# Expert mixing on VectorE, all clips on GpSimd, and more PSUM banks for the last rounds of a fused transformer layer

## The chip, the cores and the metric

The kernel runs on one core of a Trainium2 chip. The metric is the device time of one execution in microseconds, the median over several runs. TensorE is called PE here, VectorE DVE, ScalarE ACT, GpSimd POOL and SyncE, which issues nearly all DMAs, SP.

## The reference

For 16 batches of 512 tokens with 128 features, in float32:

```python
xn = layernorm(x)
out = x + attn(xn) + ffn(xn)
# attn (PLAIN): 16 heads of 8
attn = exp(clip(scores - max, -50, 50)); attn / (attn.sum + 1e-6) @ v, then Wout
# ffn (ROPE): rotary q and k, softmax attention, Wo, then
x1 = rmsnorm(xn + sa) * norm1_w
shared = swiglu(x1 @ W_shared_in) @ W_shared_out
g = argmax(softmax(x1 @ Wg + bias)); w = top-2 of softmax(experts of group g) * g_prob
h = swiglu(x1 @ W1_shared)
routed = sum over 8 experts e of (h @ W2_experts[e]) * w[:, e]
ffn = rmsnorm(x1 + shared + routed) * norm2_w
```

The lower clip of the PLAIN weights has to be kept: every weight below exp(-50) is raised to it.

## The kernel before, in words

The order on every engine is written out by hand and is the same for all engines: for `b` from -1 to 18 an **even** and an **odd** step, each of 64 quarters `t` (16 heads by 4 tiles of 128 rows). In the even step PE makes the PLAIN scores of batch `b` and the shifted ROPE scores of batch `b-1`; in the odd step the ROPE scores of `b` and the shifted PLAIN scores of `b`. Per quarter: `score` on PE (L550) into one of three banks `score_ps`, `maximum` on DVE (L857), `shift` on PE (L565) into one of three banks `shift_ps`, `weigh` (exp) on ACT (L693) into `weights`, which holds 8 heads. `score` of quarter t waits for the maximum of quarter t-3 (its bank), `shift` likewise for ACT. Every fourth quarter PE does one `value` (L585), the product with v, into `o_ps`; a group of four heads (a quad) starts with a wait for its weights.

PLAIN weights are clipped in place. POOL clips 12 of the 16 heads (`clip`, L1048, one instruction of 128x2048); DVE clips heads 3, 7, 11 and 15 (L865, two instructions of 128x1024 each), six of the eight in the odd step at t = 17, 18, 33, 34, 49, 50 and two at t = 1, 2 of the next even step. `value` of a PLAIN quad waits for both counters, `clip_pool` and `clip_dve`. Quad q starts at t = 16q+23 of the odd step (quad 3 at t = 7 of the next even step).

The eighth PSUM bank, `side_ps`, takes all other products, the **side jobs**. The tables `EVEN` and `ODD` give the quarter after which PE issues each, `LAG` the batch it belongs to, `AT` the quarter at which other engines handle it. As there is one bank, each job waits until the job before it was read (`side_free`). Lag -2 jobs, in the even step: x1T, gates, then `up0, down0 ... up3, down3` (L644; tanh of up on ACT at L778, two products on DVE at L902 and L908), `shared_out` (L649). In the odd step: `exp0` to `exp7`, each the product of one tile with four experts, 128x512 (L657), with `y_rope` (L614) between exp6 and exp7. POOL's router (L1068 to L1103) makes `gate`, the weight of each expert for each token.

Mixing before: ACT copies the four quarters of an exp bank, scaled by `gate`, to `spread` (L727, 128x128 four times, two at the job's quarter and two at the next, after which the bank is free); POOL adds them with three instructions (L1110, L1113, L1115) into `out_sb`.

Norms: POOL squares (`square_x1`, `square_out`), DVE sums (L884), POOL makes the root (L1032, L1035), ACT scales by it (L737, four of 128x128), POOL multiplies by the norm's weights (L1041) and, for the output, adds the residual (L1159). SP stores and loads in one queue, in program order; each `hold` is a wait.

The last rounds: scores end with b = 15. The odd step of b = 16 has the exp jobs of batch 14 and `y_rope` of batch 15, the even step of b = 17 x1T to `shared_out` of batch 15, its odd step the exp jobs of batch 15, and b = 18 the output norm of batch 15.

```python
def weight_experts(b, n, half):      # ACT
    for e in (2 * half, 2 * half + 1):
        last = act.activation(spread[:, n % 2, e, :], bank(f"exp{n}")[:, 128 * e:128 * e + 128],
                              ACT.Copy, scale=gate[:, n // 2, ...])
```

Of the kernel before, what the change touches and what calls it, by code (L numbers as in the profile page):

```python
# [31 lines left out]
ALU = mybir.AluOpType  # L32
# [3 lines left out]
BF16 = mybir.dt.bfloat16  # L36
# [39 lines left out]
AT = {"merge": 40, "invert": 28, "hi0": 8, "hi1": 11, "mid0": 11, "mid1": 24, "copy1": 18, "copy0": 52, "z": 28,  # L76
      "shares": 36, "top": 27, "square_x1": 47, "scale_x1": 53, "square_out": 5, "scale_out": 16, "stats": 36,
      "moments": 49, "act_x1T": 0, "act_max_rope1": 0, "act_up": 0, "act_max_plain0": 1, "act_v": 1,
      "act_max_plain1": 0, "act_xnT": 1, "act_q_plain": 1, "act_q_plain_2": 3, "act_k_plain": 0,
      "act_k_plain_2": 2, "act_exp": 0, "act_max_rope0": 0, "dve_gates": 0, "dve_up": 2, "dve_down": 1,  # L80
      "dve_y_plain": 1, "dve_shared_out": 0, "dve_q_plain": 2, "dve_k_plain": 1, "dve_y_rope": 3, "dve_job": 1,
      "act_exp_gap": 1}
ORDER = [name for name, _ in EVEN + ODD]
FIRST_LOOP, LAST_LOOP = 3, B - 2
# [7 lines left out]
def side_bank(job):  # L92

    return 0


def side_uses(b, job):

    bank, at = side_bank(job), ORDER.index(job)
    same = [n for n in ORDER if side_bank(n) == bank]  # L100
    before = [n for n in same if ORDER.index(n) < at]
    if not isinstance(b, int):
        head = sum(live(c, LAG[n]) for c in range(-1, FIRST_LOOP) for n in same)
        return (b + (-FIRST_LOOP)) * len(same) + (head + len(before))
    return sum(live(c, LAG[n]) for c in range(-1, b) for n in same) + sum(live(b, LAG[n]) for n in before)
# [43 lines left out]
def layer_kernel(nc, x, wq, wkcT, wk, wvcT, wvp, wvr, wo, w_up, w_out, w2, w_gate, bias, norms, consts, out):  # L149
    ctx = ExitStack()  # L150
    with ctx:
# [84 lines left out]
        spread = sb("spread", [128, 2, 4, 128])  # L236
        two = sb("two", [128, 2, 128])
        one = sb("one", [128, 128])
# [52 lines left out]
        clip_dve = sem("clip_dve")  # L291
# [23 lines left out]
        mixed = sem("mixed")  # L315
        rms_used = [sem("rms_used_x1"), sem("rms_used_out")]
# [3 lines left out]
        side_full = [sem("side_full")]  # L320
        side_free = [sem("side_free")]
# [31 lines left out]
        def full(eng, b, job):  # L353

            eng.wait_ge(side_full[side_bank(job)], side_uses(b, job) + 1)

        def free(job):

            return side_free[side_bank(job)]

        def taken(eng, b, job):

            if live(b, LAG[job]):
                eng.wait_ge(side_free[side_bank(job)], side_uses(b, job) + 1)

        def bank(job):
            return side_ps[:, side_bank(job), :]
# [161 lines left out]
        def _(pe):  # L529
# [39 lines left out]
            def value(b, lag, a, quad, tile):  # L569
# [21 lines left out]
            def side(b, job):  # L591
# [3 lines left out]
                to, at = bank(job), side_bank(job)  # L595
# [88 lines left out]
        def _(act):  # L684
# [11 lines left out]
            def copy_max(b, job):  # L696
                lag, a, gh = LAG[job], int(job[4:-1] == "rope"), int(job[-1])
                if live(b, lag):
                    full(act, b, job)

                    need(act, max_landed[1 - a], cnt(b, lag + a - 1, 64, 32 * (gh + 1)))
                    act.activation(max_rows[:, gh, :], bank(job).bitcast(BF16)[0:24, 0:S],
                                   ACT.Copy).then_inc(free(job), 1)
# [9 lines left out]
            def copy_side(b, job, dst):  # L713
                if live(b, LAG[job]):
                    full(act, b, job)
                    act.activation(dst, bank(job), ACT.Copy).then_inc(free(job), 1)

            def weight_experts(b, n, half):

                if live(b, -2):  # L720
                    if half == 0:
                        full(act, b, f"exp{n}")
                        act.wait_ge(route, cnt(b, -2, ROUTE_A + ROUTE_B, ROUTE_A + ROUTE_B))
                        if n >= 2:
                            act.wait_ge(mixed, cnt(b, -2, 24, 3 * (n - 2) + 1))
                    for e in (2 * half, 2 * half + 1):
                        last = act.activation(spread[:, n % 2, e, :], bank(f"exp{n}")[:, 128 * e:128 * e + 128],  # L727
                                              ACT.Copy, scale=gate[:, n // 2, 4 * (n % 2) + e:4 * (n % 2) + e + 1])
                    if half == 1:
                        last.then_inc(free(f"exp{n}"), 1)  # L730

            def scale(b, dst, which, lag):

                if live(b, lag):
# [25 lines left out]
            def even(b):  # L760
                for t in range(UNIT):
# [9 lines left out]
                    for n in range(4):  # L771
                        if t == after("even", f"up{n}", AT["act_up"]) and live(b, -2):
# [5 lines left out]
                            act.activation(tanh[:, :], bank(f"up{n}"), ACT.Tanh, scale=0.5).then_inc(tanh_done, 1)  # L778
# [17 lines left out]
            def odd(b):  # L796
                for t in range(UNIT):
# [7 lines left out]
                    part(b, 1, t, "q_plain", after("odd", "q_plain", AT["act_q_plain"]), PLAIN, bank("q_plain"), q_parts, True)  # L805
                    part(b, 1, t, "q_plain", after("odd", "q_plain", AT["act_q_plain_2"]), PLAIN, q_rest[:, :], q_parts, False)
                    part(b, 1, t, "k_plain", after("odd", "k_plain", AT["act_k_plain"]), PLAIN, bank("k_plain"), k_parts, True)
                    part(b, 1, t, "k_plain", after("odd", "k_plain", AT["act_k_plain_2"]), PLAIN, k_rest[:, :], k_parts, False)
                    for n in range(8):
                        for half in range(2):  # L810
# [473 lines left out]
```

## Time and profile before

| | us |
|---|---|
| median of 3 runs | 1968.94 (1968.68 to 1974.44) |
| the profiled execution: its time | 1971.31 |
| the profiled execution: its span | 1969.5 |
| busy: PE, DVE, ACT, POOL | 1798.6, 1633.5, 1446.3, 1180.6 |
| one round (even and odd step) in the middle | 112.6 |

Busy time is summed per engine over the span. PE's matmuls overlap (score and shift of one quarter run side by side), and their ends are modelled, so that PE's busy share says little about its slack: the starts of its instructions tell more. The chain of waits follows the last instruction back to what released it, step by step; its shares are of the span.

### The profile page before, as it was taken

To read this page: it belongs to the slowest core of one execution; us is meant where nothing else is said; L and a number is where in the kernel's file an instruction comes from. 1 tells how busy PE (TensorE), PEld (TensorE's weight loads), DVE (VectorE), ACT (ScalarE), POOL (GpSimd) and SP (SyncE) were. 2 spreads that over 40 slices of the span, in tenths; PEclk is the share of its full clock that TensorE was granted. 3 is DMA by queue.
4 is the path that set the end of the run, shared out by engine and by line. 5 is a ranking of instruction groups with operands and counts; after the bars stand their busy time and mean duration, and the time that the engine had idled before them with its cause. 6 is when DMAs were issued, how large, how long until landed. Compare 5 with 4: busy or idle time off the path is not lost.

```text
span 1969.5 us, 33956 instructions
## 1 busy us (share of the span) xinstructions
PE 1798.6 (91%) x10244; PEld 526.8 (27%) x10244; DVE 1633.5 (83%) x2741; ACT 1446.3 (73%) x3095; POOL 1180.6 (60%) x1759
## 2 busy tenths in 40 slices
PE   5888899999999999999999999999999999999964
PEld 1122222222222232222222232222222222222222
DVE  4999998979899898989889898989989898987110
ACT  1378777778787788788777788777778887877622
POOL 3344548466674847567584856657485666738244
PEclk9899999999999999999999999999999999999977
DMA  4122222212122221212222121212222121220100
GB/s 123 31 64 73 72 70 59 76 56 84 57 63 76 60 80 56 84 57 71 70 58 81 57 81 57 82 57 59 81 61 78 56 85 57 62 69 28 45 25 6
DMA packets 120255, 126.34 MB, mean 64 GB/s; under 512 B 35196, under 2 KB 86780, under 8 KB 119932
## 3 DMA queue, kind: packets, MB, share of 16 engines
q1 hardware_dynamic: 119112, 123.39, 21.0%
q8 instruction: 81, 1.33, 0.3%
q10 hardware_dynamic: 960, 0.79, 0.2%
q14 instruction: 102, 0.84, 0.1%
HBM read 29.11 MB, written 22.02 MB: 26 GB/s over the span
## 4 chain that ended last, share of the span: by engine, by line
PE 55%; DVE 27%; SPq 7%; issue 4%; DMA 3%; ACT 3%; POOL 1%; POOLq 0%; ACTq 0%; DVEq 0%
DVE negmax L857 18%; PE score_ps L550 15%; PE o_ps L585 13%; PE side_ps L657 13%; SPq L394 6%; PE side_ps L644 4%; DVE weights L865 2%; PE side_ps L626 2%; PE side_ps L630 2%; PE side_ps L614 1%; DMA res_old<-res_new 1%; PE shift_ps L565 1%; PE side_ps L649 1%; DVE hidden L902 1%; PE side_ps L600 1%
## 5 line engine op out<-in xcount | busy, mean ns | idle before, releaser
L857 DVE TENSOR_REDUCE negmax<-score_ps 128x1 f32<-128x512 f32 x2048 | 1293.5, 681 | 167.5 <-PE score_ps L550 160.2
L693 ACT ACTIVATE weights<-shift_ps 128x512 f32<-128x512 f32 x2048 | 1114.2, 604 | 273.6 <-PE shift_ps L565 249.6
L550 PE MATMUL score_ps<-kt,qt 48*128 48x512 bf16 x2048 | 670.0, 394 | 74.6 <-DVE negmax L857 55.7
L565 PE MATMUL shift_ps<-qt,kt 51*128 51x512 bf16 x2048 | 655.8, 387 | 8.5 <-DMA qt<-max_rows 5.3
L585 PE MATMUL o_ps<-weights,vt 128*32 128x512 f32 x4096 | 551.4, 611 | 0.4 <-POOL weights L1048 0.4
L1048 POOL TENSOR_SCALAR weights<-weights 128x2048 f32<-128x2048 f32 x192 | 366.0, 1906 | 207.6 <-ACT weights L693 189.6
L550 PEld LDWEIGHTS score_ps<-kt,qt 48*128 48x128 bf16 x2048 | 148.7, 94 | 850.0 <-DVE negmax L857 746.8
L657 PE MATMUL side_ps<-w_sb,hidden 128*128 128x512 f32 x512 | 255.7, 622 | 18.6 <-ACT spread L727 14.0
L727 ACT ACTIVATE spread<-side_ps,gate 128x128 f32<-128x128 f32 x512 | 159.5, 372 | 134.2 <-PE side_ps L657 132.4
L644 PE MATMUL side_ps<-x1T,w_up_sb 128*128 128x512 f32 x256 | 151.7, 676 | 16.0 <-DVE hidden L902 8.6
L565 PEld LDWEIGHTS shift_ps<-qt,kt 51*128 51x128 bf16 x2048 | 150.3, 94 | 43.3 <-ACT weights L693 30.8
L1110 POOL TENSOR_TENSOR two<-spread 128x256 f32<-128x256 f32 x128 | 97.1, 759 | 97.2 <-ACT spread L727 59.7
L865 DVE TENSOR_SCALAR weights<-weights 128x1024 f32<-128x1024 f32 x128 | 137.0, 1071 | 0.0
L585 PEld LDWEIGHTS o_ps<-weights,vt 128*32 128x32 f32 x4096 | 81.3, 108 | 171.5 <-issue 159.3
L657 PEld LDWEIGHTS side_ps<-w_sb,hidden 128*128 128x128 f32 x512 | 87.4, 190 | 137.7 <-issue 62.6
L1115 POOL TENSOR_TENSOR out_sb<-out_sb,one 128x128 f32<-128x128 f32 x128 | 62.9, 491 | 10.0
L778 ACT ACTIVATE tanh<-side_ps 128x512 f32<-128x512 f32 x64 | 38.7, 605 | 36.0 <-PE side_ps L644 36.0
L1113 POOL TENSOR_TENSOR one<-two 128x128 f32<-128x128 f32 x128 | 58.2, 455 | 10.0
L626 PE MATMUL side_ps<-xnT,wq_sb 128*128 128x512 f32 x96 | 57.8, 686 | 2.8 <-DVE q_rest L954 1.4
L902 DVE SCALAR_TENSOR_TENSOR hidden<-tanh,side_ps 128x512 f32<-128x512 f32 x64 | 43.4, 679 | 20.3 <-ACT tanh L778 20.3
L1041 POOL TENSOR_TENSOR out_sb<-out_sb,norm_sb 128x512 f32<-128x512 f32 x16 | 20.4, 1275 | 64.0 <-ACT out_sb L737 64.0
L644 PEld LDWEIGHTS side_ps<-x1T,w_up_sb 128*128 128x128 f32 x256 | 39.7, 196 | 69.5 <-DVE hidden L902 36.0
(108 smaller groups left out, 1407.5 us busy)
## 6 DMA issues: line engine op xcount, KB each, us to landing
qt<-q_parts SPq DMA_DIRECT2D x768, 32.0 KB
kt<-k_parts SPq DMA_DIRECT2D x744, 32.0 KB
o_rows<-o_sb SPq DMA_DIRECT2D x64, 256.0 KB, 2.0
swung<-turned SPq DMA_DIRECT2D x64, 128.0 KB, 2.4
heads_raw<-o_rows SPq DMA_DIRECT2D x64, 128.0 KB
inv_wide<-inv_rows SPq DMA_DIRECT2D x32, 256.0 KB, 3.3
x_in<-in_x_dram SPq DMA_DIRECT2D x16, 256.0 KB, 3.5
xn_mid<-xn_new SPq DMA_DIRECT2D x16, 256.0 KB, 3.4
```

The costliest lines, as they stand in the source:

```text
L394: eng.dma_start(to[a][row:row + 8, 4 * gh:4 * gh + 4, :], parts[a][c:128:4, part[t], :]).then_inc(qk_landed[a][gh], 16)
L550: pe.matmul(score_ps[:, score_bank(a, t), :], qt[a][row:row + HROWS, slot, 128 * tile:128 * tile + 128], kt[a][row:row + HROWS, slot, :], ...
L565: pe.matmul(shift_ps[:, shift_bank(a, t), :], kt[a][row:row + HROWS + MROWS, slot, 128 * tile:128 * tile + 128], qt[a][row:row + HROWS + M ...
L585: mm = pe.matmul(o_ps[32 * j:32 * j + 32, :], vt[a][:, tile, 4 * (quad // 2) + j, 16 * ab:16 * ab + 32], weights[:, 4 * (quad % 2) + j, ti ...
L626: pe.matmul(to, w, xnT[:, :], start=True, stop=True).then_inc(side_full[at], 1)
L644: pe.matmul(to, w_up_sb[:, w, :], x1T[:, :], start=True, stop=True).then_inc(side_full[at], 1)
L657: mm = pe.matmul(to, hidden[:, 2 + c, 128 * tile:128 * tile + 128], w2_sb[:, c, 512 * e:512 * e + 512], start=(c == 0), stop=(c == 1))
L693: act.activation(weights[:, i % 8, tile, :], shift_ps[:, shift_bank(a, t), :], ACT.Exp, scale=SCALE).then_inc(weighed, 1)
L727: last = act.activation(spread[:, n % 2, e, :], bank(f"exp{n}")[:, 128 * e:128 * e + 128], ACT.Copy, scale=gate[:, n // 2, 4 * (n % 2) + e ...
L857: dve.tensor_reduce(negmax[:, i // 8, tile, i % 8:i % 8 + 1], score_ps[:, score_bank(a, t), :], AX.X, ALU.max, negate=True).then_inc(max_t ...
L865: dve.tensor_scalar(half, half, FLOOR, None, ALU.max).then_inc(clip_dve, 1)
L1048: pool.tensor_scalar(weights[:, i % 8], weights[:, i % 8], CEILING, FLOOR, ALU.min, ALU.max).then_inc(clip_pool, 1)
```

## The change

- `weight_experts` on ACT and `mix` on POOL go. DVE gets a `mix`: per exp job two halves at the job's quarter and the next, each of two instructions of 128x128 that multiply a quarter of the bank by its `gate` and add it to `out_sb` or to a second sum `others`. POOL adds the two sums once per batch (`join`) before it squares the output.
- DVE's `clip` goes; POOL clips all 16 heads, heads 3, 7 and 11 in the odd step and 15 first in the next even step. POOL's order in both steps is written anew: `divide(ROPE)` after clip 6, `finish` after the router's first part.
- In b = 16 exp n uses score bank n % 3. In b = 17 up, down and shared_out use the score, shift and output banks as listed in `LAST_BANKS` (down3 the side bank), exp n bank 2 + n % 6. The first use waits for the last score, shift or value of that bank.
- For the last batch the scaling, the norm's weights and the residual go to DVE (`last_norm`).
- A few quarters move: z 28 to 26, shares 36 to 34, square_x1 47 to 45, ACT's copy of v one quarter earlier, its second part of q one later.

```diff
+LAST_BANKS = {"up0": 1, "down0": 2, "up1": 3, "down1": 4, "up2": 5, "down2": 6, "up3": 7, "shared_out": 1}
+def side_bank(b, job):
+    if job[:3] == "exp" and b == B:
+        return 1 + int(job[3:]) % 3
+    if b == B + 1 and job[:3] == "exp":
+        return 2 + int(job[3:]) % 6
+    if b == B + 1 and job in LAST_BANKS:
+        return LAST_BANKS[job]
     return 0
...
                     if a == PLAIN:
-                        pe.wait_ge(clip_pool, cnt(b, lag, 12, 3 * quad + 3))
-                        pe.wait_ge(clip_dve, cnt(b, lag, 8, 2 * quad + 2))
+                        pe.wait_ge(clip_pool, cnt(b, lag, 16, 4 * quad + 4))
...
+            def mix(b, n, half):
+                tile, e = n // 2, 2 * half
+                if half == 0:
+                    full(dve, b, f"exp{n}")
...
+                dve.scalar_tensor_tensor(out=out_sb[:, tile, :], in0=product(0), scalar=share_of(0),
+                                         in1=out_sb[:, tile, :], op0=ALU.mult, op1=ALU.add)
+                if n % 2 == 0 and half == 0:
+                    last = dve.tensor_scalar(others[:, tile, :], product(1), share_of(1), None, ALU.mult)
+                else:
+                    last = dve.scalar_tensor_tensor(out=others[:, tile, :], in0=product(1), scalar=share_of(1),
+                                                    in1=others[:, tile, :], op0=ALU.mult, op1=ALU.add)
+                last.then_inc(mixed if half == 0 else free(b, f"exp{n}"), 1)
+            def last_norm(dst, which, signal, value):
+                dve.wait_ge(rms_done, 2 * B - 2 + 2 * which)
+                for tile in range(NT):
+                    scaling = dve.scalar_tensor_tensor(out=dst[:, tile, :], in0=dst[:, tile, :],
+                                                       scalar=rms[:, which, tile:tile + 1], in1=norm_sb[:, which, :],
+                                                       op0=ALU.mult, op1=ALU.mult)
...
+            def join(b):
+                if live(b, -3):
+                    taken(pool, b + (-1), "exp7")
+                    pool.tensor_tensor(out_sb[:], out_sb[:], others[:], ALU.add).then_inc(joined, 1)
```

DVE in the odd step, from the add of `y_rope` (`x`) to the rotary products (`roped`), before:

```order
L880 TENSOR_TENSOR x<-side_ps,xn_old 128x512 [waits side_full,side_free,old_landed]
L857 TENSOR_REDUCE negmax<-score_ps 128x1 [waits scored] x4
L884 TENSOR_REDUCE sums<-tanh 128x4 [waits squared]
L857 TENSOR_REDUCE negmax<-score_ps 128x1 [waits scored] x2
L865 TENSOR_SCALAR weights<-weights 128x1024 [waits weighed]
L857 TENSOR_REDUCE negmax<-score_ps 128x1 [waits scored]
L865 TENSOR_SCALAR weights<-weights 128x1024 [waits weighed]
L857 TENSOR_REDUCE negmax<-score_ps 128x1 [waits scored] x4
L969 TENSOR_TENSOR roped<-side_ps,const_sb 128x512 [waits swung_q,rope_rest,side_full]
```

and in the change:

```order
L880 TENSOR_TENSOR x<-side_ps,xn_old 128x512 [waits side_full0,side_free0,old_landed]
L864 TENSOR_REDUCE negmax<-score_ps 128x1 [waits scored] x2
L928 TENSOR_REDUCE sums<-tanh 128x4 [waits squared]
L864 TENSOR_REDUCE negmax<-score_ps 128x1 [waits scored]
L904 SCALAR_TENSOR_TENSOR out_sb<-side_ps,gate,out_sb 128x128 [waits side_free0,side_full0]
L907 TENSOR_SCALAR others<-side_ps,gate 128x128
...
L864 TENSOR_REDUCE negmax<-score_ps 128x1 [waits scored] x7
L1017 TENSOR_TENSOR roped<-side_ps,const_sb 128x512 [waits swung_q,rope_rest,side_full0]
```

The two clips before `roped` are gone and two halves of the mix of exp7 stand between the maxima instead; the sum of squares comes two maxima earlier.

POOL in the odd step, from clip 6 on, in the change (`headsT` is `divide`, `tanh<-x` is `square_x1`):

```order
L1096 TENSOR_SCALAR weights<-weights 128x2048 [waits weighed]
L1175 TENSOR_TENSOR headsT<-heads_raw,inv_wide 128x512 [waits side_full0,rows_moved,inv_back]
L1096 TENSOR_SCALAR weights<-weights 128x2048 [waits weighed] x3
L1053 CAST max_parts<-negmax 128x8x4 [waits max_taken]
...
L1207 TENSOR_TENSOR tanh<-x 128x512 [waits side_free0]
L1096 TENSOR_SCALAR weights<-weights 128x2048 [waits weighed]
L1072 COPY vt<-v_stage 128x32x8 [waits side_free0,valued]
...
L1083 TENSOR_TENSOR rms<-sums,minus_half 128x4 [waits mean_done]
L1096 TENSOR_SCALAR weights<-weights 128x2048 [waits weighed] x2
```

Clip 7, on which quad 1 waits, now stands behind `divide`, which waits for a DMA (`inv_back`); clip 11, on which quad 2 waits, behind the square and the root, where clip 10 stood before.

PE in b = 17, from x1T to shared_out, before:

```order
L600 MATMUL side_ps<-const_sb,x 128x128 [waits x1_done,side_free]
L600 MATMUL side_ps<-const_sb,x 128x128 x3
L639 MATMUL side_ps<-w_gate_sb,x1T 128x10 [waits side_free]
L639 MATMUL side_ps<-w_gate_sb,x1T 128x10 x3
L644 MATMUL side_ps<-x1T,w_up_sb 128x512 [waits side_free] x8
L649 MATMUL side_ps<-w_out_sb,hidden 128x128 [waits side_free]
```

and in the change (`side_free1` to `side_free3` are the score banks, `weighed` the shift banks, `o_copied` the output bank):

```order
L664 MATMUL side_ps<-w_gate_sb,x1T 128x10 [waits side_free0]
L664 MATMUL side_ps<-w_gate_sb,x1T 128x10 x3
L669 MATMUL score_ps<-x1T,w_up_sb 128x512 [waits side_free1]
L669 MATMUL score_ps<-x1T,w_up_sb 128x512 [waits side_free2]
L669 MATMUL score_ps<-x1T,w_up_sb 128x512 [waits side_free3]
L669 MATMUL shift_ps<-x1T,w_up_sb 128x512 [waits weighed] x3
L669 MATMUL o_ps<-x1T,w_up_sb 128x512 [waits o_copied]
L669 MATMUL side_ps<-x1T,w_up_sb 128x512 [waits side_free0]
L674 MATMUL score_ps<-w_out_sb,hidden 128x128 [waits side_free0,side_free1]
```

Each of the eight up and down jobs waited for the reading of the one before it; in the change each has a bank of its own, and only shared_out comes back to one of them.

## Rows read from the trace of the kernel before

**Rows 1.** Chain of waits by line, 58 to 230 us, then 230 to 1820 us.
```profile
by line: DVE negmax L857 25.7%; SPq L394 17.0%; PE score_ps L550 11.9%; issue 7.8%; PE o_ps L585 6.3%; DVE weights L865 3.8%; PE side_ps L626 3.1%; ACT weights L693 2.4%; DMA o_rows<-o_sb 2.4%; POOL weights L1048 2.2%; SPq L441 1.7%; DMA in
...
by line: DVE negmax L857 17.9%; PE score_ps L550 17.3%; PE o_ps L585 14.5%; PE side_ps L657 13.5%; SPq L394 5.7%; PE side_ps L644 3.5%; issue 2.9%; DVE weights L865 2.3%; PE side_ps L630 1.8%; PE side_ps L626 1.8%; DMA res_old<-res_new 1.5%
```

**Rows 2.** Chain of waits, end of an odd step (start us, us, engine and line).
```profile
1007.67 0.60 DVE weights L865
...
1008.87 1.96 DVE weights L865
```

**Rows 3.** PE's timeline, same odd step (start, busy us; in brackets idle before).
```profile
976.88 0.39 PE L550 MATMUL score_ps<-kt,qt 48*128 48x512 bf16 x1
...
978.95 1.98 PE L657 MATMUL side_ps<-w_sb,hidden 128*128 128x512 f32 x4
...
997.35 1.07 PE L585 MATMUL o_ps<-weights,vt 128*32 128x512 f32 x8
...
1011.48 0.39 PE L550 MATMUL score_ps<-kt,qt 48*128 48x512 bf16 x1 [1.11 <-DVE negmax L857]
...
1012.40 1.07 PE L585 MATMUL o_ps<-weights,vt 128*32 128x512 f32 x8
```

**Rows 4.** Lines by source: min/median/max ns of one, first and last start us, forms.
```profile
L865 DVE TENSOR_SCALAR weights<-weights x128: 681/930/2369, 89.4 to 1816.4; 128x1024 f32<-128x1024 f32 x128
L1048 POOL TENSOR_SCALAR weights<-weights x192: 1892/1892/2082, 78.5 to 1814.0; 128x2048 f32<-128x2048 f32 x192
L727 ACT ACTIVATE spread<-side_ps,gate x512: 358/368/389, 291.8 to 1957.4; 128x128 f32<-128x128 f32 x171
L847 DVE COPY wv_sb<-o_ps x1: 281/281/281, 20.7 to 20.7; 128x128 f32<-128x128 f32 x1
```

**Rows 5.** DVE's timeline in an even step, 128x128 read between maxima.
```profile
942.73 0.28 DVE L933 BATCH_NORM_STATS2 stats<-x_in 128x6 f32<-128x128 f32 x1
942.94 1.27 DVE L857 TENSOR_REDUCE negmax<-score_ps 128x1 f32<-128x512 f32 x2
```

**Rows 6.** The page, DMA issues (issues, KB each, median us from issue to landing).
```profile
inv_wide<-inv_rows SPq DMA_DIRECT2D x32, 256.0 KB, 3.3
```

**Rows 7.** SP's timeline, its issue in the same odd step and for the last batch.
```profile
989.83 0.56 SPq L468 DMA_DIRECT2D inv_wide<-inv_rows  x1
...
1879.74 0.55 SPq L468 DMA_DIRECT2D inv_wide<-inv_rows  x1
```

**Rows 8.** POOL's timeline, same odd step: divide, and clip 10.
```profile
997.25 1.28 POOL L1133 TENSOR_TENSOR headsT<-heads_raw,inv_wide 128x512 f32<-128x512 f32 x1
...
1008.39 1.89 POOL L1048 TENSOR_SCALAR weights<-weights 128x2048 f32<-128x2048 f32 x1
```

**Rows 9.** Chain of waits over the last 100 us.
```profile
1888.45 1.17 PE side_ps L614 x8
...
1898.01 1.10 PE side_ps L600 x4
...
1902.03 2.09 PE side_ps L644 x2
...
1927.47 3.77 PE side_ps L649 x16
...
1956.46 1.42 issue
...
1959.73 1.05 POOL tanh L1152
...
1963.00 1.35 issue
...
1965.69 1.30 POOLq L151
```

**Rows 10.** Windows near the end: us; busy of PE, PEld, DVE, ACT, POOL; PEclk.
```profile
1898.00:1928.00 30.00, 20.07 (x30) 7.06 (x31) 6.82 (x14) 4.25 (x10) 11.71 (x34) 0.50 0.05 18
1932.00:1957.00 25.00, 15.88 (x32) 5.42 (x32) 0.02 (x1) 8.38 (x30) 11.41 (x21) 1.00 0.00 0
```

More of the change, by code:

```diff
@@ L89, in live, with uses_of_banks @@
     return not isinstance(b, int) or 0 <= b + lag < B
-def side_bank(job):
-    return 0
-def side_uses(b, job):
[L99 to L105, printed above, removed]
+def side_bank(b, job):
[5 more added lines that the diff above has]
+        return LAST_BANKS[job]
+    return 0
+def uses_of_banks():
+    used, seen = [0] * 8, {}
+    for b in range(-1, B + 3):
+        for job in ORDER:
+            if live(b, LAG[job]):
+                bank = side_bank(b, job)
+                seen[b, job] = used[bank]
+                used[bank] += 1
+    return seen
+SIDE_USES = uses_of_banks()
+def side_uses(b, job):
+    return SIDE_USES[b, job]
 def cnt(b, lag, per, k):
@@ L235, in layer_kernel @@
         square = tanh[:, :].rearrange("p (t c) -> p t c", t=NT)
-        spread = sb("spread", [128, 2, 4, 128])
-        two = sb("two", [128, 2, 128])
-        one = sb("one", [128, 128])
+        others = sb("others", [128, NT, 128])
         hidden = sb("hidden", [128, 4, S])
@@ L701, in copy_max @@
                     need(act, max_landed[1 - a], cnt(b, lag + a - 1, 64, 32 * (gh + 1)))
-                    act.activation(max_rows[:, gh, :], bank(job).bitcast(BF16)[0:24, 0:S],
-                                   ACT.Copy).then_inc(free(job), 1)
+                    act.activation(max_rows[:, gh, :], bank(b, job).bitcast(BF16)[0:24, 0:S],
+                                   ACT.Copy).then_inc(free(b, job), 1)
             def copy_o(b, job):
@@ L715, in copy_side @@
                     full(act, b, job)
[L716 to L730, printed above, removed]
+                    act.activation(dst, bank(b, job), ACT.Copy).then_inc(free(b, job), 1)
             def scale(b, dst, which, lag):
-                if live(b, lag):
+                if live(b, lag) and b + lag < B - 1:
                     act.wait_ge(rms_done, norms_done(b, lag, which) + 1)
@@ L777, in even @@
                                 need(act, summed, norms_done(b, -1, 0))
-                            act.activation(tanh[:, :], bank(f"up{n}"), ACT.Tanh, scale=0.5).then_inc(tanh_done, 1)
+                            act.activation(tanh[:, :], bank(b, f"up{n}"), ACT.Tanh, scale=0.5).then_inc(tanh_done, 1)
                     if t == AT["copy1"]:
@@ new lines, in last_norm @@
+            def last_norm(dst, which, signal, value):
[4 more added lines that the diff above has]
+                                                       op0=ALU.mult, op1=ALU.mult)
+                scaling.then_inc(signal, 1)
+                if which == 1:
+                    dve.wait_ge(signal, value)
+                    dve.wait_ge(res_moved, 16 * B)
+                    dve.tensor_tensor(dst[:], dst[:], res_old[:], ALU.add).then_inc(final_done, 1)
@@ L953, in odd @@
                             parts = q_parts if job[0] == "q" else k_parts
-                            dve.tensor_tensor(rest[:, :], bank(job), parts[PLAIN][:, 0, :],
-                                              ALU.subtract).then_inc(free(job), 1)
+                            dve.tensor_tensor(rest[:, :], bank(b, job), parts[PLAIN][:, 0, :],
+                                              ALU.subtract).then_inc(free(b, job), 1)
+                    for n in range(8):
+                        for half in range(2):
+                            if t == after("odd", f"exp{n}", AT["dve_exp"]) + half:
+                                mix(b, n, half)
                     if t == AT["invert"]:
```

143 lines of the change are left out of this document (73 added, 70 removed).

## The prediction

> **What bounds the kernel now.** I read the chain of waits first, by line, because busy shares average over stages with different limits. In the fourteen full rounds (230 to 1820 us) no single engine holds it: the maxima on DVE and the scores, values and experts on PE share most of it, and DVE's clip line, which the change removes, has 2.3%; in rounds 0 and 1, without expert jobs, it has 3.8% [rows 1]. These shares are ceilings for what the clips can give back: 2.3% of 1590 us is 36.6 us, 3.8% of 172 us is 6.5 us.
>
> Then I looked at where in a round the clips are on the chain. At the end of an odd step both clips follow one another on it with a maximum between, 0.60 and 1.96 us, so 2.56 us in all [rows 2]. The second takes nearly three times the shortest of its kind, 0.68 us [rows 4]. PE's timeline of the same stretch says the same from the other side: a score waits 1.11 us for a maximum [rows 3], and that maximum stood behind the clips. The earlier clips of the step lie in the stretch of the expert jobs, where PE's instructions stand end to end and DVE waits for scores; there I give their removal nothing.
>
> Last I read the final 100 us as a chain of its own. Nearly every side job there waits until the one bank has been read [rows 9], while four engines are mostly idle [rows 10].
>
> **The change part by part, in the rounds.** *Clips off DVE.* The end of the odd step loses 2.56 us on the chain [rows 2]. *Mixes onto DVE.* Two halves of exp7, four instructions, come into the same stretch. No row shows this instruction. The nearest row by shape is a read of 128x128 in a stream of DVE work, which starts 0.21 us before the next one (942.73 to 942.94, [rows 5]); a lone copy out of PSUM took 0.281 us; ACT's version with a scalar per row took 0.358 to 0.389 us [rows 4]. I take 0.2 us in a stream, with 0.39 as the upper end. Four of them are 0.8 us, so a round keeps 2.56 - 0.8 = 1.8 us, and fourteen rounds 25 us. The ends are 0 (something else binds as soon as the clips are gone) and the 36.6 us of the chain.
>
> [...]
>
> *Mixes in the stretch of the expert jobs.* Here they must not hold the bank: one expert job ends where the next score starts, at 976.88, and the next begins at 978.95 [rows 3], so 2.07 us are left to read the bank. In DVE's order that is two mixes, a maximum (0.6 us, the clip of the same size in rows 2 being the row for such a pace), two mixes and some 0.1 us of signal: 4m + 0.7. At m = 0.2 that is 1.5 us and costs nothing; it starts to cost at m = 0.34, which only ACT's rows exceed. ACT loses its 32 scalings of 0.37 us a round [rows 4]; it waits for PE there, so I count nothing.
>
> *All clips on POOL.* A clip of one head takes it 1.89 us [rows 4], and four more a batch are 7.6 us, against which it loses its additions of the mixing. POOL has room; the question is the order. `divide` now stands before clip 7. The inverse sums are issued at 989.83 [rows 7] and land 3.3 us later [rows 6], divide takes 1.28 and clip 7 1.89 [rows 8], so clip 7 ends at about 996.4, and the values that wait for it started at 997.35 [rows 3]: 0.9 us to spare. Clip 11 takes the place of clip 10, which ended at 1010.28 [rows 8]; the values of quad 2 started at 1012.40 [rows 3] and would start 1.8 earlier, at 1010.6: 0.3 us to spare. I take both as just hidden. *finish* behind the router's first part, and the moved quarters, change no wait that I find on the chain: nothing. *Rounds 0 and 1* have clips and no mixes: I take 5 of the 6.5 us.
>
> **The end.** Six terms, each from rows 9. (1) The expert jobs of batch 14 no longer wait for one bank, so `y_rope` waits for its heads alone: inverse sums issued at 1879.74 [rows 7] + 3.3 [rows 6] + 1.28 [rows 8] = 1884.3 in place of 1888.45: 4.1 us. (2) From `y_rope` to x1T are 9.56 us (1888.45 to 1898.01), in which the norm's scaling stands on ACT behind the last expert job and its spread; without these I take 6.75, for `y_rope`, the add, the norm's square, sum and root, and its last step on DVE: 2.8 us. (3) The eight up and down jobs take 1902.03 to 1927.47, 25.4 us, as each waits for tanh or product before it. With a bank each they go at PE's pace: 2.09 us a job at the clock of 0.50 granted here [rows 10], and with the last product behind them 17.5 us in all, or about 9.3 at the full clock. I take three jobs at half and five at full speed, 12.4: a gain of 13, bounds 7.9 and 16. (4) shared_out, 3.77 us, would take half at the full clock; I take 0.9. (5) From its end at 1931.24 to the last expert job's at 1956.46 are 25.2 us for eight; with six banks they go back to back, which I take as 1.92 us each (the 1.98 of rows 3 less a small overlap with the next), 15.4: a gain of 9.8. (6) Last mix to the square, 1956.46 to 1959.73, 3.27 us, becomes four mixes and POOL's addition, 2.3: 0.9. And from the root's end at 1963.00 to the end of POOL's last product, 1965.69 + 1.30, 4.0 us become eight small DVE instructions, 1.6: 2.3. Together 33.8, taken as 34; from 28 (half clock throughout the up and down jobs) to 37.
>
> [...]
>
> **Sum.** 34 + 25 + 5 = 64 us off the profiled execution's 1971.31: 1907. The median of the runs stands 2.4 below that execution, so the forecast is 1905.
>
> **The rivals.** *The end of the odd step gives nothing.* DVE is the engine with little slack there, and the maxima may go on binding, or PE may wait for exp. Then 34 + 5 remain: 1930. For it: much of the chain is maxima [rows 1]; against: the 1.11 us that PE waited.
>
> *POOL is late.* Clip 11 has 0.3 us to spare by my reckoning; one more product or root ahead of it (1.3 us) or a whole clip (1.9) makes quad 2, or with a slower DMA quad 1, late by that in each round: 18 to 27 us over fourteen rounds, so 1923 to 1932.
>
> *The mixes cost what the lone copy did*, 0.28 us [rows 4]. That still fits the 2.07 us, but the four in the end of the odd step cost 0.08 more each, 4.5 us over fourteen rounds: 1910. [...]
>
> *Slower.* If a mix takes more than 0.34 us, the expert bank comes free late, (4m + 0.7 - 2.07) for each of 8 jobs in 14 rounds, 112 times. At ACT's longest, 0.39 us, that is 21 us and the change still wins. It decides from 0.485 us, where it eats all 64; at 0.55 it is 93, and 93 - 64 = 29 us more than now: 1998. Against it: no row of a 128x128 instruction is that long.
>
> **How the numbers follow.** The forecast has 0.55, the odd step's end giving nothing 0.15 (1930), POOL late 0.14 (1923 to 1932), mixes at 0.28 us 0.08 (1910), slower by the mixes 0.04 (1998), and better than the forecast, with the clips' whole share of the chain and the full clock, 0.04: 1969 - 36.6 - 6.5 - 37 = 1889. The range of 1888 to 1938 holds that low end and the late rivals, the 1930 with some of the end's 34 us missing as well. A measurement of this kernel can tell 0.3%, 5.9 us, from no change. The end alone gives five times that, by mechanisms that need only free banks, so faster has 0.93; same has 0.03, where late POOL and dear mixes nearly eat it; slower 0.04.
>
> **What would show it.** In the changed profile: mixes that start 0.2 us apart and, in the rounds, expert jobs that wait for no bank; no idle of more than 0.3 us before the values of quads 1 and 2; a round of 110.8 in place of 112.6 us; the eight up and down jobs back to back, the last expert jobs 1.9 us apart, and some 34 us less from the last score to the end. The prediction is wrong if values wait for POOL's clips, if the mixes' starts lie over 0.34 us apart, or if the clock stays at 0.50 to the end.

## The result and the profile after

The change takes 1905.77 us (median of 4 runs, 1902.59 to 1911.27) against 1969.36 for the kernel before in the same series; the ratio is 0.9675, 95% interval 0.9646 to 0.9703. The forecast was 1905, and it was right in direction, size and range. Its parts were not all right; the sum hides that some came out smaller and others larger.

The first and last value product tell how the gain splits. This is the view by source, before and after: count, min/median/max ns, first and last start in us.

```profile
L585 PE MATMUL o_ps<-weights,vt x4096: 592/616/1062, 94.8 to 1871.5; 128*32 128x512 f32 x196
```

```profile
L603 PE MATMUL o_ps<-weights,vt x4096: 590/616/1062, 91.6 to 1843.5; 128*32 128x512 f32 x196
```

The last value starts 28.0 us earlier (1871.5 to 1843.5), and from there to the end of the span it is 65.8 us (1909.3 - 1843.5) in place of 98.0 (1969.5 - 1871.5): 32.2 us from the end, 60.2 in all. Predicted were 30 and 34.

The 2048 scores stand in the same order in both traces, so the start of one and the same score can be compared. Over the thirteen rounds of b = 2 to 14 the change gains 1.80 us a round in the mean, of which 1.73 arise between quarters 48 and 56 of the odd step, where the prediction had put them. Single rounds gain from -1.5 to 5.6 us (median 1.77). The widest of these lose 3.4 to 3.9 us more than their neighbours at the border of their two steps (b = 3 before, b = 4 and 14 after): PE waits for DMAs there (in b = 4 after 0.62 us for the keys and 1.08 us more), and then works for a while at a granted clock of 0.50, in b = 4 from 502.5 to 505.9 us. Up to the start of b = 2 the gain is 1.0 us, since 4.5 in b = 0 are followed by a loss of 3.4 in b = 1; b = 15 adds the remaining 3.6.

The page after, busy time, the chain by engine, and three groups of its costliest (busy us, mean ns | idle before, releaser):

```profile
PE 1789.6 (94%) x10244; PEld 528.7 (28%) x10244; DVE 1646.5 (86%) x3134; ACT 1312.8 (69%) x2575; POOL 1075.1 (56%) x1452
...
PE 54%; DVE 26%; SPq 9%; issue 5%; DMA 4%; ACT 2%; POOL 1%; POOLq 0%; DVEq 0%; ACTq 0%
...
L1096 POOL TENSOR_SCALAR weights<-weights 128x2048 f32<-128x2048 f32 x256 | 484.5, 1893 | 286.2 <-ACT weights L718 271.5
...
L603 PE MATMUL o_ps<-weights,vt 128*32 128x512 f32 x4096 | 551.3, 611 | 2.3 <-POOL weights L1096 2.0
...
L682 PE MATMUL side_ps<-w_sb,hidden 128*128 128x512 f32 x448 | 222.2, 619 | 2.9 <-DVE x L880 2.9
```

DVE is busier than before by 13 us and POOL less busy by 105: the mixes cost DVE more than the clips gave back, and the time still fell. PE hardly waits for POOL's clips (2.0 us, 1.5 of them in b = 1), and no expert job in the side bank waits for a mix: the 2.9 us are exp7 behind the add of `y_rope`, as before.

In the odd step that [rows 2] and [rows 3] come from, POOL now looks like this; the same step lies 13.3 us earlier in the trace.

```profile
980.96 1.27 POOL L1175 TENSOR_TENSOR headsT<-heads_raw,inv_wide 128x512 f32<-128x512 f32 x1 [5.63 <-DMA inv_wide<-inv_rows]
982.31 5.84 POOL L1096 TENSOR_SCALAR weights<-weights 128x2048 f32<-128x2048 f32 x3
...
994.95 3.87 POOL L1096 TENSOR_SCALAR weights<-weights 128x2048 f32<-128x2048 f32 x2
```

And PE's values of quads 1 and 2, and the one longer wait that is left, as the timeline has them:

```profile
984.25 1.07 PE L603 MATMUL o_ps<-weights,vt 128*32 128x512 f32 x8
...
997.74 1.06 PE L603 MATMUL o_ps<-weights,vt 128*32 128x512 f32 x8
...
1003.84 0.39 PE L569 MATMUL score_ps<-kt,qt 48*128 48x512 bf16 x1 [0.83 <-DVE negmax L864]
```

POOL waits 5.63 us for the inverse sums, and clip 7, right behind the product, ends at about 984.2: the values start at 984.25. Over the rounds of b = 2 to 15 they start 0.05 to 0.77 us after that clip. Clip 11 ends at 996.85 and quad 2 starts 0.9 us later, in nearly every round. The 1.11 us that a score waited for a maximum [rows 3] are gone from its place, and 0.83 us stand further on, behind the rotary products.

DVE's timeline of the mix of exp7 in that step:

```profile
991.93 0.34 DVE L904 SCALAR_TENSOR_TENSOR out_sb<-side_ps,gate,out_sb 128x128 f32<-128x128 f32 x1
992.19 0.34 DVE L909 SCALAR_TENSOR_TENSOR others<-side_ps,gate,others 128x128 f32<-128x128 f32 x1
992.44 0.68 DVE L864 TENSOR_REDUCE negmax<-score_ps 128x1 f32<-128x512 f32 x1
```

One mix starts 0.26 us before the next instruction; the prediction took 0.2, its rival 0.28.

The end, as the chain of waits has it:

```profile
1856.49 1.13 PE side_ps L639 x8
1857.62 3.35 PE score_ps L682 x4
...
1862.25 2.91 DVE x L917 x4
...
1865.30 1.10 PE side_ps L625 x4
...
1869.02 5.33 PE score_ps L669 x6
...
1881.47 3.65 PE score_ps L674 x16
1885.12 3.43 PE score_ps L682 x8
...
1898.89 0.35 DVE out_sb L904
...
1900.22 1.27 POOL out_sb L1157
...
1905.14 0.88 DVE out_sb L917 x3
```

Against [rows 9]: x1T still comes 8.81 us after `y_rope`, the up and down jobs take half of what they took, and the eight expert jobs lie between 1885 and 1899.

### The profile page after: what moved, and what is told of

Same layout as the page of the kernel before. It is cut to its first block, busy times and chain, and to the rows that moved or that the text cites. A ratio compares the mean times of both kernels' runs of the same rounds, so it can differ in the third digit from the quotient of the medians.

```text
span 1909.3 us, 33382 instructions
## 1 busy us (share of the span) xinstructions
PE 1789.6 (94%) x10244; PEld 528.7 (28%) x10244; DVE 1646.5 (86%) x3134; ACT 1312.8 (69%) x2575; POOL 1075.1 (56%) x1452
## 4 chain that ended last, share of the span: by engine, by line
PE 54%; DVE 26%; SPq 9%; issue 5%; DMA 4%; ACT 2%; POOL 1%; POOLq 0%; DVEq 0%; ACTq 0%
DVE negmax L864 17%; PE score_ps L569 16%; PE o_ps L603 14%; PE side_ps L682 10%; SPq L413 7%; PE side_ps L669 3%; PE side_ps L651 2%; PE side_ps L655 2%; PE side_ps L639 1%; PE shift_ps L584 1%; DVE hidden L946 1%; DVE roped L1017 1%; DMA res_old<-res_new 1%; DVE hidden L952 1%; PE side_ps L674 1%
## 5 line engine op out<-in xcount | busy, mean ns | idle before, releaser
L1096 POOL TENSOR_SCALAR weights<-weights 128x2048 f32<-128x2048 f32 x256 | 484.5, 1893 | 286.2 <-ACT weights L718 271.5
L682 PE MATMUL side_ps<-w_sb,hidden 128*128 128x512 f32 x448 | 222.2, 619 | 2.9 <-DVE x L880 2.9
L669 PE MATMUL side_ps<-x1T,w_up_sb 128*128 128x512 f32 x242 | 136.1, 644 | 6.8 <-DVE hidden L952 3.0
L904 DVE SCALAR_TENSOR_TENSOR out_sb<-side_ps,gate,out_sb 128x128 f32<-128x128 f32 x224 | 77.6, 346 | 46.0 <-PE side_ps L682 45.1
L682 PEld LDWEIGHTS side_ps<-w_sb,hidden 128*128 128x128 f32 x448 | 76.0, 189 | 102.0 <-issue 53.5
L1175 POOL TENSOR_TENSOR headsT<-heads_raw,inv_wide 128x512 f32<-128x512 f32 x32 | 40.8, 1276 | 112.5 <-DMA inv_wide<-inv_rows 106.7
L909 DVE SCALAR_TENSOR_TENSOR others<-side_ps,gate,others 128x128 f32<-128x128 f32 x168 | 57.6, 343 | 0.0
L727 ACT ACTIVATE max_rows<-side_ps 24x512 bf16<-24x512 bf16 x64 | 37.1, 579 | 27.1 <-PE side_ps L632 27.1
L736 ACT ACTIVATE o_sb<-o_ps 128x512 f32<-128x512 f32 x64 | 38.5, 601 | 19.8 <-PE o_ps L603 18.5
L1220 POOL TENSOR_SCALAR xn_new<-x_in,moments,ln_rstd 128x128 f32<-128x128 f32 x64 | 50.2, 796 | 1.7
```

The source lines that it names most:

```text
L669: pe.matmul(to, w_up_sb[:, w, :], x1T[:, :], start=True, stop=True).then_inc(side_full[at], 1)
L682: mm = pe.matmul(to, hidden[:, 2 + c, 128 * tile:128 * tile + 128], w2_sb[:, c, 512 * e:512 * e + 512], start=(c == 0), stop=(c == 1))
L904: dve.scalar_tensor_tensor(out=out_sb[:, tile, :], in0=product(0), scalar=share_of(0), in1=out_sb[:, tile, :], op0=ALU.mult, op1=ALU.add)
L1096: pool.tensor_scalar(weights[:, i % 8], weights[:, i % 8], CEILING, FLOOR, ALU.min, ALU.max).then_inc(clip_pool, 1)
```

## The experiments

Scores' and values' starts are compared with the kernel named, in the profiled runs, one execution each; medians stand beside their ratio to the kernel before, with its 95% interval.

**1. The change with one bank.** `side_bank` returns 0 for all.

```diff
 def side_bank(b, job):
-    if job[:3] == "exp" and b == B:
-        return 1 + int(job[3:]) % 3
...
     return 0
```

> The change with every side job in the one side bank again, in the last rounds too; the rest of the change stays. Theory (the end's gain comes from the banks, the rounds' gain from clips and mixes, and the two add up): y_rope 4.0, the up and down jobs 13.0 and the last eight expert jobs about 13 us later (an expert job then takes its 1.9 plus two halves of mix and two signals, 3.4 in all, in place of 1.72): 1905.8 + 30 = 1936 us, with the start of every round as in the change (28 us before the kernel before at the last value). Rival (the end is faster because DVE mixes and norms, banks or not): under 1915. Rival (the banks matter in the rounds too): start of the last round more than 2 us later than in the change.

1942.03 us, ratio 0.9843 (0.9810 to 0.9876). The end takes 97.2 us in place of 65.8, 31.4 more. No round is later than in the change; the last value even starts 4.0 us earlier. That comes mostly in b = 4 (2.7) and b = 14 (1.6), at the border of the steps, where the change works for a while at a granted clock of 0.50 (from 502.5 and from 1618.6 us) and this kernel does not. Nothing shows that the banks cause it. The up and down jobs take 25.4 us again, the kernel before's figure to the tenth. So the end's gain is the banks', and none of the rounds' gain is.

**2. The kernel before with the banks alone.** `side_bank`, one pair of semaphores per bank and the waits of a first use come from the change; ACT and POOL mix, DVE clips.

> The kernel before with only the extra banks of the last rounds; ACT and POOL mix, DVE clips, ACT and POOL do the last norm. Theory: the rounds as before, and of the 32 us of the end 28 (y_rope 4, up and down 13, last expert jobs 11): 1969.4 - 28 = 1941. Rival (without mixing on DVE the last expert jobs are held by ACT's four copies and POOL's three additions, 2.2 us a job or more): 1945 to 1950.

1944.45 us, ratio 0.9854 (0.9816 to 0.9891). The last value starts when it did before, and the end takes 71.0 us: 27.0 us less of the 28 expected. The last eight expert jobs take 14.2 us on PE, in the change 13.9, so PE is not held. But POOL's three additions go on at 1.87 us a job, and end 4.9 us after the last expert job (3.1 in the kernel before):

```profile
1928.98 0.73 POOL two L1139
...
1930.85 0.73 POOL two L1139
...
1932.18 0.47 POOL out_sb L1144
```

So the rival is out for PE's jobs, but not for what follows them; the time lies 3.5 us above the theory's and 0.6 below the rival's. The change has 5 us beyond this at the end: 4.3 behind the last expert job (mix, join and norm), 0.7 between `y_rope` and x1T.

**3. The kernel before with the clips alone on POOL.**

```diff
                 clip(b, 6)
+                clip(b, 7)
                 clip(b, 8)
...
                 clip(b, 10)
+                clip(b, 11)
                 mix(b, 6)
```

(clip 3 likewise; clip 15 opens the next even step; DVE's clips go.)

> The kernel before with POOL clipping all 16 heads; ACT and POOL go on mixing, one bank. Theory (POOL has no room for the clips at the right time unless its mixing goes): clip 11 would end about 2.4 us after the values of quad 2 want it, and divide comes 1.9 us later, so the 2.56 us a round that DVE's clips cost are given back: 1965 to 1990, PE's idle before the values now ends with POOL's clip. Rival (the clips on DVE are the whole cost, POOL has time): 1969.4 - 36 = 1933.

2029.33 us, ratio 1.0281 (1.0232 to 1.0331): slower, by more than expected. The last value comes 48 us later than before. The group of the values on its page:

```profile
L584 PE MATMUL o_ps<-weights,vt 128*32 128x512 f32 x4096 | 558.7, 619 | 21.6 <-POOL weights L1036 21.6
```

PE idles 21.6 us for POOL's clips, before the change 0.4. The loss of 3.35 us a round sits at quarters 40 to 47 of the odd step (2.1) and in the first eight of the even step (2.5); the end of the odd step does gain, 1.2 us. POOL has the time in the sum, and not at the place.

**4. The change with DVE's clips back.**

```diff
-                clip(b, 3)
...
-                clip(b, 11)
+                    if t > 16 and t % 16 in (1, 2):
+                        clip(b, t // 4 - 1, t % 16 - 1)
```

> The change with DVE clipping heads 3, 7, 11 and 15 as before; DVE mixes, the banks stay. Theory (DVE can take the mixes only because the clips go): at the end of the odd step clips and mixes, 2.56 us a round more than in the change, and in the stretch of the expert jobs a clip ahead of a mix holds the bank 0.4 to 1.7 us too long twice a round: 3.3 to 6 us a round, 1950 to 1990, most likely 1965. Rival (only the end of the odd step counts): 1905.8 + 36 = 1942. Rival (the mixes cost DVE nothing that PE waits for): about 1910.

1938.39 us, ratio 0.9824 (0.9782 to 0.9865). The rounds lose 2.4 us each against the change, 32.7 at the last value, less than any of my figures but the last rival's: only 0.6 of it at the end of the odd step, where I had put 2.56, and 1.5 in the stretch of the expert jobs. With the end's 32 us it beats the kernel before, but its last value is 4.7 us later. So, in the orders that were tried, mixing on DVE needs the clips gone, and clips on POOL need the mixing gone: neither part has a gain of its own in the rounds. That DVE's clips cost 0.6 here and 2.56 there, with the same instructions, I did not understand until experiment 8.

**5 and 6. One and two more reads of each expert bank.** Before each first half, or each half:

```diff
+                if half == 0:
+                    dve.scalar_tensor_tensor(out=spare[:, half, :], in0=product(1), scalar=share_of(1),
+                                             in1=norm_sb[:, 0, :], op0=ALU.mult, op1=ALU.add)
```

> The change with one more weighted read of the expert bank (128x128, into a spare tile) per expert job on DVE, in its first half: five reads in place of four. A read takes 0.26 us of DVE's stream in the change, and the bank comes free about 0.25 us before PE wants it. Theory (reads are hidden up to that threshold, and count only at the end of the odd step): 0.26 to 0.6 us a round, 4 to 8 us: 1910 to 1914. Rival (every us on DVE counts): 8 x 0.26 x 14 = 29: 1935. Rival (DVE has slack at the end of the odd step too): 1906.

> The same with two more reads per job, one in each half: six. Theory (past the threshold): the bank comes free 0.27 us late at six or seven jobs a round, and 0.52 at the end of the odd step: 2.1 us a round, 30 us: 1936. Rival (proportional): 58 us, 1964. Rival (no threshold, slack everywhere): under 1912.

1924.16 us (0.9754, 0.9724 to 0.9783) and 1958.22 us (0.9934, 0.9913 to 0.9955). The rounds lose 1.0 and 3.0 us, 12.4 and 44.5 at the last value, where 4 to 8 and 30 were expected and 29 and 58 would be proportional. The groups of the expert jobs, of one and then of two more reads:

```profile
L683 PE MATMUL side_ps<-w_sb,hidden 128*128 128x512 f32 x448 | 222.2, 618 | 6.4 <-DVE others L913 3.0
```

```profile
L683 PE MATMUL side_ps<-w_sb,hidden 128*128 128x512 f32 x448 | 222.2, 618 | 28.1 <-DVE others L913 25.2
```

There is a threshold: the second read costs its full 2.1 us a round (8 x 0.26), the first half of that. But five reads already lie past it: 3.0 us of waits for the bank, none with four, and in all 0.7 us a round in the stretch of the expert jobs and 0.5 after it. The change uses nearly all that DVE had in this stretch, and the rival "slower" stood closer than its 0.34 us a mix said.

**7. The product of the heads twice**, so that clip 7 comes 1.3 us later.

```diff
+                    if a == ROPE:
+                        pool.tensor_tensor(spare[:, :], heads_raw[:, :], inv_wide[:, :], ALU.mult)
                     pool.tensor_tensor(headsT[:, :], heads_raw[:, :], inv_wide[:, :], ALU.mult).then_inc(normed, 1)
```

> The change with POOL doing the product of the ROPE heads with the inverse sums twice in the odd step (the first into a spare tile), so that clip 7 comes 1.3 us later. In the change the values of quad 1 start 0.05 to 0.77 us after clip 7's end, 0.35 in the mean. Theory (POOL is just on time there, and what it is late by is lost): 1.0 us a round, 14 us: 1920, with PE's idle before the values of quad 1 ended by POOL's clip. Rival (the end of the odd step, which waits for DVE, absorbs it): under 1910.

1925.99 us, ratio 0.9760 (0.9732 to 0.9788). Quad 1 now starts 0.05 us after clip 7 in every round from b = 1 on, and a round loses 0.84 us; the last value is 13.8 us later, as expected.

```profile
L604 PE MATMUL o_ps<-weights,vt 128*32 128x512 f32 x4096 | 551.0, 611 | 15.6 <-POOL weights L1097 15.3
```

POOL is just on time there, and what it is late by is not made up at the end of the step.

**8. The kernel before with clip 10 earlier.** One line moves on POOL.

```diff
                 clip(b, 9)
+                clip(b, 10)
                 place_v(b, ROPE)
                 root(b, -1, 0)
-                clip(b, 10)
```

> The kernel before with POOL's clip 10 ahead of the copy of v and the root, by which it starts 2.5 us earlier and no longer overlaps DVE's second clip of 1.96 us at the end of the odd step. Nothing else moves. [...] Rival (the clip waits for its weights): still 2.05, 1969.

1958.69 us, ratio 0.9933 (0.9911 to 0.9955), where 1956 was expected. The rounds gain 1.6 us in the mean of b = 2 to 14, 1.4 of it between quarters 48 and 56 of the odd step, where the change gains 1.73. The last score starts 24.9 us earlier and the last value 17.8: after the last score 7.0 us are lost again, in a step in which PE waits 2.89 us for POOL's `max_parts` and then works at a granted clock of 0.50 from 1798.2 to 1808.4 us; the kernel before has the full clock from its last score to its last value. DVE's second clip of the pair, in the kernel before and here:

```profile
1007.58 0.69 DVE L865 TENSOR_SCALAR weights<-weights 128x1024 f32<-128x1024 f32 x1
...
1008.78 2.05 DVE L865 TENSOR_SCALAR weights<-weights 128x1024 f32<-128x1024 f32 x1
```

```profile
1000.20 0.77 DVE L865 TENSOR_SCALAR weights<-weights 128x1024 f32<-128x1024 f32 x1
...
1001.49 0.68 DVE L865 TENSOR_SCALAR weights<-weights 128x1024 f32<-128x1024 f32 x1
```

Before, POOL's clip 10 ran from 1008.39 to 1010.28 [rows 8]; DVE's clip came 0.39 us after its start and ended 0.55 us after its end. Out of POOL's way it takes 0.68 us. So over half of what the clips cost DVE there was waiting for POOL. The other clips of the kernel before agree: 72 of the 128 took over 0.9 us, and all of these started while POOL ran an instruction and ended 0.54 to 0.55 us after its end; the 20 that started with POOL idle took 0.68 to 0.69 us. The same shows in experiment 4, where POOL's clips stand elsewhere (median 0.685 us in place of 0.930). In the two views above the wait is 1.4 us of the clip (2.05 in place of 0.68). By what means POOL's instruction holds DVE's, no run shows. The mixes read PSUM and one operand of SBUF, and took 0.339 to 0.353 us in all 448 of the side bank in the change, 280 of which ran beside an instruction of POOL.

**9 to 12. Two reorders**, with the change again beside them.

> The change itself, unaltered, beside the next two on the same chip: 1906 us, 65.8 us from the last value to the end.

1908.58 us (0.9680, 0.9653 to 0.9707), profiled end 66.6 us.

> The change with POOL's clip 7 ahead of the product of the ROPE heads, which waits for a DMA. Theory (POOL is just on time in the change, so there is nothing left to gain): values of quad 1 start over 1.5 us after clip 7, and the time is that of the change within 2 us. Rival (the 0.05 us rounds cost something): 3 to 6 us less.

```diff
-                divide(b, ROPE)
                 clip(b, 7)
+                divide(b, ROPE)
```

1901.42 us, ratio 0.9648 (0.9621 to 0.9674): the theory is wrong, by 7 us in the medians, though the two intervals still overlap. In the steady rounds it does gain nothing (median 0.0). In the odd step of round b = 1 alone it gains 4.6 us against the first profile of the change and 6.0 against the second. POOL's product and clip 7 there, and PE's first value of quad 1, in the change, and POOL's here:

```profile
199.57 1.26 POOL L1175 TENSOR_TENSOR headsT<-heads_raw,inv_wide 128x512 f32<-128x512 f32 x1 [4.50 <-DMA inv_wide<-inv_rows]
200.92 5.84 POOL L1096 TENSOR_SCALAR weights<-weights 128x2048 f32<-128x2048 f32 x3
...
202.87 1.93 PE L603 MATMUL o_ps<-weights,vt 128*32 128x512 f32 x8 [1.50 <-POOL weights L1096]
```

```profile
193.10 3.86 POOL L1096 TENSOR_SCALAR weights<-weights 128x2048 f32<-128x2048 f32 x2
199.12 1.27 POOL L1175 TENSOR_TENSOR headsT<-heads_raw,inv_wide 128x512 f32<-128x512 f32 x1 [2.16 <-DMA inv_wide<-inv_rows]
```

In that early round the inverse sums come late, and in the change the finished weights of head 7 wait behind them. PE waits 1.50 us for the clip, and its granted clock is 0.50 from 195.3 to 209.0 us, in clip_7_first from 197.5 to 200.9; how the loss divides between the wait and the clock is not shown. The other 5.8 us by which its last value is earlier than in the second profile of the change come mostly in b = 4 (3.0) and b = 15 (2.2), at the border of the steps: the change has a stretch at a granted clock of 0.50 from 503.4 and one from 1732.2 us, clip_7_first none from 202 to 1846. Nothing shows that the order of POOL causes these.

> The change with the end reordered: the last expert job of batch 14 runs ahead of y_rope, where PE is idle, DVE's sums for the router come after the last product of the up and down jobs, and POOL joins batch 14's output only after DVE has scaled x1. Theory (in the change y_rope to x1T takes 8.81 us because the norm's last step stands behind exp7's mixes on DVE and then takes 0.73 us a tile beside POOL's additions, against 0.28 in the final norm): the four take about 0.28 each, y_rope to x1T takes 6.5, shared_out starts 0.7 us sooner after up0, 3 us in all: 62.8 us from the last value to the end, 1903. [...]

```diff
+                        if b == B and job == "exp6":
+                            side(b, "exp7")
...
-                    if t == AT["shares"] and live(b, -2):
+                    if t == (AT["shares"] if b <= B else 44) and live(b, -2):
...
+                    if b == B + 1:
+                        pool.wait_ge(x1_done, B)
                     join(b)
```

1905.18 us, ratio 0.9671 (0.9645 to 0.9696); the end takes 61.9 us in place of 66.6.

```profile
1852.00 1.14 PE side_ps L639 x8
...
1857.34 1.15 DVE x L920 x4
1858.62 1.10 PE side_ps L625 x4
```

`y_rope` to x1T takes 6.62 us, where 6.5 was expected and the change has 8.81 (9.81 in its second profile): the four scalings take 1.15 us, not 2.91 beside POOL's additions. They read two operands of SBUF. From up0 to shared_out it is 10.9 us, not 12.6. Part is lost again, since the mixes now wait for `gate`: the last expert job's end to the end of the span takes 12.3 us, not 10.4. The 4.7 us of the whole end are not all the reorder's: clip_7_first, whose end is ordered as in the change, takes 62.6 us for it, as its jobs from up0 on had more of the full clock (11.4 us to shared_out, and shared_out 2.0 us in place of 3.7). Beside that run the reorder is worth 0.8 us.

> The change with clip 7 ahead of the product of the ROPE heads and with the reordered end. Theory (the two act in different places, so they add up): the rounds of clip_7_first, the last value at about 1832 us, the end of end_reordered, 62 us from there: 1894 to 1899, ratio to the kernel before 0.963 to 0.965. Rival (the end's gain in end_reordered was the clock's): as clip_7_first, 1901.

1899.87 us, ratio 0.9644 (0.9625 to 0.9663); the end takes 61.6 us, the last value starts at 1836.3, not 1832; against clip_7_first, b = 4, 14 and 15 lose 4.3 us, with stretches at a granted clock of 0.50 from 1609.7 and 1725.7 us. The rival is not out: with the change's order of the end clip_7_first takes 62.6 us. The kernel with both has the lowest median of all, 8.7 us under change_again's and 1.6 under clip_7_first's, which ran in another series: that it beats the change is likely (its slowest run, 1903.04, is 0.6 us above the fastest of change_again), that it beats clip 7 alone is not shown.

## Why the prediction was right, step by step

**Right: the end of the odd step.** 1.8 us a round were predicted and 1.80 measured in the mean, at that place, and that they agree so closely is luck. Two errors cancel in it. Four mixes cost 1.04 us in place of 0.8 (0.26 each), so the chain's 2.56 should have left 1.5; the end of the odd step gave 1.7 (medians, quarters 48 to 63) and the first eight quarters of the even step 0.3, where I had counted nothing for clip 15. And the 2.56 us were read rightly but not understood: over half was DVE waiting for POOL, and one line moved on POOL gives the kernel before 1.6 us a round with DVE's clips still there (experiment 8). That is nearly the whole gain of the rounds, without any work moved to another engine. The spread stood in [rows 4], 681 ns at the least and 2369 at the most for one form, and I took it as given. For the price of a mix the rival with 0.28 us was nearer than the forecast's 0.2, at a measured 0.26.

**Right: the threshold holds.** The expert jobs wait for no mix. Its formula, 4m + 0.7 within 2.07 us, gives 1.74 at m = 0.26 and would have let a fifth read through; experiment 5 shows that a fifth costs 1.0 us a round.

**Wrong in its terms: POOL's slack.** 0.9 us for quad 1 and 0.3 for quad 2 were 0.05 to 0.77 and 0.90. The inverse sums came later than the issue plus 3.3 us that I used (in the step shown they were issued at 977.06, and the product started 3.9 us later, at 980.96), and quad 2's values start later than I had moved them. That POOL is hidden in the steady rounds came out, with nothing to spare (experiment 7). The prediction's own sign of being wrong, values that wait for POOL's clips, is met in b = 1 (1.50 us).

**Wrong: rounds 0 and 1.** "I take 5 of the 6.5 us" gave 1.0: 4.5 in b = 0, and 3.4 lost in b = 1. The step that failed is that `divide` ahead of clip 7 costs nothing: I checked it in one steady round, and in round b = 1 PE loses 4.6 to 6.0 us by it (clip_7_first). I took a share of the chain before for what would be left over, without asking what binds next in those rounds.

**The end**, by PE's starts of its jobs in the two traces:

| | before | after | gain | predicted |
|---|---|---|---|---|
| last value to `y_rope` | 16.9 | 13.0 | 3.9 | 4.1 |
| `y_rope` to x1T | 9.6 | 8.8 | 0.8 | 2.8 |
| x1T to up0 | 4.0 | 3.6 | 0.4 | 0 |
| up0 to shared_out | 25.4 | 12.6 | 12.8 | 13.0 |
| shared_out to the last expert job's end | 29.1 | 17.4 | 11.7 | 10.7 |
| from there to the end | 13.0 | 10.4 | 2.5 | 3.2 |

The sum is 32.2 of 33.8. The term that was mis-sized is `y_rope` to x1T: the norm's scaling left ACT's queue, but on DVE it again stands behind the last expert job's mix, and then it takes 2.91 us beside POOL. Experiment end_reordered takes both away and gets the 2.2 us.

The up and down jobs came out near the 12.4 us taken, with three at the granted clock of 0.50 and five at the full one, but by two errors that cancel. PE did the eight in 10.0 us, about 1.8 and 0.9 us a job, since a job starts before the one ahead of it has ended (by 0.16 to 0.21 us, by PE's timeline); the 2.09 us at the half clock, and half of it at the full one, give 11.5. Then PE waited 2.62 us for DVE's last product, for which the sum leaves 0.9: the last jobs wait for tanh and products one after another, with the router's sums between them on DVE.

```profile
1877.82 1.02 PE L669 MATMUL side_ps<-x1T,w_up_sb 128*128 128x512 f32 x2
1881.47 3.65 PE L674 MATMUL score_ps<-w_out_sb,hidden 128*128 128x128 f32 x16 [2.62 <-DVE hidden L952]
```

The 11.7 of the next line are mixed too. shared_out took 3.65 us, the half clock again, so its 0.9 by the clock failed; 1.1 came instead because the first expert job no longer waits until DVE has read the bank. The eight expert jobs took 13.9 us in place of 15.4. The last line's eight small DVE instructions are five in the kernel (four scalings and one addition, 1.9 us).

## What to carry to other kernels

Before work is moved off an engine because its instructions are long, look at the shortest of the same form: if some take three times that (here 2.05 us and 0.68), ask which instruction of another engine runs beside them, and try the order first. Two moves that each need the other's room can only be judged together, since here each alone loses in the rounds. A slack of half a microsecond that is read in one steady round says nothing of the first rounds: in b = 1 POOL's product waited 4.50 us for the inverse sums here, and PE 1.50 us for the clip behind it.

## What was not expected of the hardware

- A DVE clip in place, and a scaling with two operands in SBUF, waited for POOL's running instruction: 2.05 us in place of 0.68 (clip), 2.91 in place of 1.15 (four scalings). Not every instruction of POOL holds a clip: the fifteen that started beside POOL's root, with 0.72 us of it left, took 0.68 to 0.69. A mix out of PSUM was not held: 0.339 to 0.353 us throughout. The trace has 0.34 us for one mix of 128 elements and 0.26 from one start to the next. In the rounds no expert job waited for a mix, and no run tried wider ones.
- The clock at the end differs from run to run for the same order of instructions: from shared_out to the first expert job are 3.5 us in the change and 1.9 in clip_7_first, whose last jobs stand in the same order. In the change PE had waited 2.62 us before it (2.84 in clip_7_first), and the granted clock was 0.76 over 1869 to 1882 us; in the other run it was 0.89 over 1857 to 1870. What decides it was not tried.
